# A two-layer graph network with mixer and expert layer: where the adjacency's product with x2 is made

### Which function is being tuned?

```python
x = x + _L0_gnn_ref(_layernorm(x), adj, W1, W2, b)      # relu(adj @ f(x) + node @ b)
x = x + _L0_ffn_ref(_layernorm(x)[None], ...)[0]        # slice softmax, hydra mixer on 64 slices, de-slice
x = x + _L1_gnn_ref(_layernorm(x), x2, adj, adj, ...)   # cxin_conv(x, adj) and cxin_conv(x2, adj), merged
x = x + _L1_ffn_ref(_layernorm(x)[None], ...)[0]        # top-2 of 8 experts
...
def _cxin_conv(x, a, eps, W, b):
    ax = a @ x
    h = ax + (1.0 + eps[0]) * ax
    for i in range(3):
        h = relu(h @ W[i].T + b[i])
    return h
```

### What was edited?

The product adj @ x2 leaves pass 2. For output blocks 3 to 7 it is made in pass 1, from the same units as the product with x0. For blocks 0 to 2 the adjacency is streamed once more (48 units) after pass 1: 16 units beside the softmax of the last block, 32 beside the mixer, whose steps are put between the units by number; there every second unit's low part is made on GpSimd. The scaled products stay on chip (`g2r`). The softmax weights are written to DRAM block by block and read back, double-buffered, for the de-slicing, which makes room for x2's parts. In pass 2 the layers of a block run one block later, as before, and its router two blocks later; single rows of the routing's scatter are spread over slots. The loops over blocks, once hardware loops, are written out.

```diff
+HX = 3
+P2 = NB + HX
...
+    swd = nc.dram_tensor("scratch_slices", (NB, P, HB * BW), F32).ap()
...
-                [("sw_t", [P, HB, N], F32)],
...
+                [("g2r", [P, N], F32), ("swb", [P, 2, HB, BW], F32)],
...
-            if (u % 4 == 3) != (which is nc.gpsimd):
+            on_pool = u % 2 == 1 if NB <= blk < P2 else u % 4 == 3
+            if on_pool != (which is nc.gpsimd):
...
+            def spill(b):
+                sp.wait_ge(sem("swt_ok"), TB * (b + 1))
+                if b > 0:
+                    sp.wait_ge(sem("sw_out"), 16 * b)
+                sp.dma_start(swd[b], swb[:, b % 2].rearrange("p h n -> p (h n)")).then_inc(sem("sw_out"), 16)
+
+            def reload(b):
+                sp.dma_start(swb[:, b % 2].rearrange("p h n -> p (h n)"), swd[b]).then_inc(sem(f"sw_in{b % 2}"), 16)
...
+            for t in range(HX * NU):
+                if t == 6:
+                    spill(NB - 2)
+                    sp.wait_ge(sem("unit_used"), NU * NB)
...
+                if t == NU + 14:
+                    sp.wait_ge(sem("sw_out"), 16 * NB)
+                    reload(0)
+                    reload(1)
+                blk, u = hole(t)
+                load_unit(sp, blk, blk - NB, u)
+            for u in range(RING):
+                load_unit(sp, P2, 0, u)
+            for b in range(2, NB):
+                sp.wait_ge(sem("out_ps"), b - 1)
+                reload(b)
...
+            def x2_unit(bank, u):
+                s = u % RING
+                for j in range(UJ):
+                    jt = u * UJ + j
+                    last = mm3(ps[:, bank, :], x2h[:, jt, :], x2l[:, jt, :], ah[:, s, j * BW:(j + 1) * BW],
+                               al[:, s, j * BW:(j + 1) * BW], jt == 0, jt == NT - 1)
+                return last
...
+                    if ib >= HX:
+                        if u == 0 and ib == HX:
+                            pe.wait_ge(sem("x2_rest"), 4)
+                        if u == 0 and ib > HX:
+                            pe.wait_ge(sem("g2_ok"), ib - HX)
+                        last = x2_unit(5, u)
                     last.then_inc(sem("unit_used"), 1)
...
+            for t in range(NU):
+                hole_unit(t)
+                post1(t, NB - 1)
...
+            for t in range(NU, HX * NU):
+                mixer_pe(t)
+                hole_unit(t)
             mixer_after(pe, "msl")
...
-                        mh, ml = ah[:, s, j * BW:(j + 1) * BW], al[:, s, j * BW:(j + 1) * BW]
-                        mm3(ps[:, ib % 2, :], x2h[:, jt, :], x2l[:, jt, :], mh, ml, jt == 0, jt == NT - 1)
-                        last = mm3(ps[:, 2 + ib % 2, :], xnh[:, jt, :], xnl[:, jt, :], mh, ml, jt == 0, jt == NT - 1)
+                        last = mm3(ps[:, 2 + ib % 2, :], xnh[:, jt, :], xnl[:, jt, :], ah[:, s, j * BW:(j + 1) * BW],
+                                   al[:, s, j * BW:(j + 1) * BW], jt == 0, jt == NT - 1)
                     last.then_inc(sem("unit_used"), 1)
-                    if not first:
-                        post2(u, ib - 1)
+                    post2(u, ib)
                     if u == 7:
                         expert_bias(ib)
...
+            def post2(slot, ib):
+                if 1 <= ib <= NB:
+                    layers(slot, ib - 1)
+                if ib >= 2:
+                    router(slot, ib - 2)
...
+            for ib in (NB, NB + 1):
+                for slot in range(NU):
+                    post2(slot, ib)
```

More of the change, by code:

```diff
@@ L350, in _ @@
             for u in range(RING, NU):
+                if u == 8:
+                    sp.wait_ge(sem("x0_rest"), NT)
+                    load(g2r[:].rearrange("p (t d) -> p t d", t=NT), A["x2"].rearrange("(t p) d -> p t d", p=P), "x2_in")
                 load_unit(sp, 0, 0, u)
-            with sp.Fori(1, NB) as ib:
+            for ib in range(1, NB):
                 for u in range(NU):
+                    if u == 6 and ib >= 2:
+                        spill(ib - 2)
                     load_unit(sp, ib, ib, u)
-            sp.wait_ge(sem("unit_used"), NU * NB)
@@ L374, in store_weights @@
                 sp.dma_start(wt[e], wst[:].bitcast(F32)).then_inc(sem("wt_stored"), 16)
-            def second(blk, ib, begin=0):
-                for u in range(begin, NU):
-                    load_unit(sp, blk, ib, u)
+            sp.wait_ge(sem("out_ps"), NB)
+            load(mlp[:], A["mlpw"], "mlp_in")
+            for ib in range(NB):
+                for u in range(RING if ib == 0 else 0, NU):
+                    load_unit(sp, P2 + ib, ib, u)
                     if u == 5:
-                        if not isinstance(ib, int) or ib > 0:
+                        if ib == 0:
+                            sp.wait_ge(sem("xn_rest"), NB)
+                            sp.wait_ge(sem("res2_ok"), NB)
+                        else:
                             sp.wait_ge(sem("m1_rest"), ib)
@@ L562, in pass1 @@
                         post1(u, ib - 1)
[L564 to L576, removed]
@@ L628, in _ @@
+            for t in range(NU, HX * NU):
+                mixer_pe(t)
+                hole_unit(t)
             mixer_after(pe, "msl")
             def deslice(b, par):
-                if not isinstance(b, int) or b >= 2:
+                if b >= 2:
                     pe.wait_ge(sem("x2_ok"), b - 1)
+                if b == 1:
+                    pe.wait_ge(sem("g2_ok"), NB)
+                pe.wait_ge(sem(f"sw_in{par}"), 16 * (b // 2 + 1))
                 for hb in range(HB):
-                    last = nc.tensor.matmul(ps[:, par, :], msl[:, hb * D:(hb + 1) * D], sw_t[:, hb, bass.ts(b, BW)],
+                    last = nc.tensor.matmul(ps[:, par, :], msl[:, hb * D:(hb + 1) * D], swb[:, par, hb, :],
@@ L637, in deslice, with x2_transposes @@
                                             start=(hb == 0), stop=(hb == HB - 1))
                 last.then_inc(sem("out_ps"), 1)
[L640 removed]
+            def x2_transposes(b, par):
                 pe.wait_ge(sem("x2_ok"), b + 1)
[L642 removed]
+                if b >= 2:
                     pe.wait_ge(sem("lc_xn"), b - 1)
@@ L712, in expert_bias @@
                 last.then_inc(sem("b1_ps"), 1)
-            def pass2(blk, ib, first):
+            pe.wait_ge(sem("x2_ok"), NB - 1)
+            pe.wait_ge(sem("lc_xn"), NB - 1)
+            for ib in range(NB):
+                if ib == 1:
+                    pe.wait_ge(sem("x2_ok"), NB)
+                    pe.wait_ge(sem("lc_xn"), NB)
+                    pe.wait_ge(sem("mlp_in"), 16)
                 for u in range(NU):
                     s = u % RING
-                    if first:
+                    if ib == 0:
@@ L739, in _ @@
-            with pe.Fori(1, NB) as ib:
-                pass2(ib + NB, ib, False)
-            for slot in range(NU):
-                post2(slot, NB - 1)
+            for ib in (NB, NB + 1):
+                for slot in range(NU):
+                    post2(slot, ib)
             pe.wait_ge(sem("macc_ok"), NB)
@@ L885, in _, with keep_x2 @@
             x0_round(NT - 1, 3)
+            def keep_x2(n, bank, blk, b):
+                act.wait_ge(sem("unit_used"), NU * (blk + 1))
+                act.wait_ge(sem("eps_ok"), 1)
+                nc.scalar.activation(g2r[:, b * BW:(b + 1) * BW], ps[:, bank, :], ACT.Copy, scale=epsb[:, 1:2]).then_inc(sem("g2_ok"), 1)
             def post1(slot, b):
+                if slot == 0 and b >= HX:
+                    keep_x2(b - HX, 5, b, b)
                 if slot == 1:
@@ L902, in post1 @@
                     q = slot - 12
+                    if q == 0 and b >= 2:
+                        act.wait_ge(sem("sw_out"), 16 * (b - 1))
                     act.wait_ge(sem("swt_ps"), TB * b + q + 1)
-                    nc.scalar.activation(sw_t[:, :, bass.ts(b * TB + q, P)],
-                                         ps[:, 5, :].rearrange("p (h n) -> p h n", h=HB), ACT.Copy).then_inc(sem("swt_ok"), 1)
-            def pass1(ib, first, last):
+                    nc.scalar.activation(swb[:, b % 2, :, q * P:(q + 1) * P],
+                                         ps[:, 3 + q % 2, :].rearrange("p (h n) -> p h n", h=HB), ACT.Copy).then_inc(sem("swt_ok"), 1)
@@ L908, in pass1, with x2_round @@
+            def x2_round(j):
+                act.wait_ge(sem("x2_in"), 16)
+                ts = slice(j * NT // 4, (j + 1) * NT // 4)
+                nc.scalar.activation(x2h[:, ts, :], x2raw[:, ts, :], ACT.Copy).then_inc(sem("x2_round"), 1)
+            split_act(act, 0, LEAD - 1)
+            for ib in range(NB):
                 for u in range(NU):
-                    nxt = after(ib, u, LEAD)
-                    if u + LEAD < NU or not last:
-                        split_act(act, *nxt)
@@ L912, in pass1 @@
-                    if not first:
+                    if u == 0 and ib > 0:
                         post1(u, ib - 1)
-            split_act(act, 0, LEAD - 1)
-            pass1(0, True, False)
-            with act.Fori(1, NB - 1) as ib:
```

(187 more changed lines are left out.)

734 lines of the change are left out of this document (390 added, 344 removed).

### Where does the old version spend its time?

The page is one execution under the profiler, slowest core; times in us unless marked ns, Lnnn a source line. Parts: engine busy times, 40 slices in busy tenths (PEclk is TensorE's granted clock), DMA queues, the critical chain, the costliest instruction groups (busy, mean ns, idle before and its releaser), DMA issues.

```text
span 1284.7 us, 17039 instructions
## 1 busy us (share of the span) xinstructions
PE 1092.7 (85%) x4803; PEld 842.1 (66%) x4803; DVE 803.2 (63%) x1874; ACT 618.3 (48%) x1134; POOL 556.8 (43%) x467
## 2 busy tenths in 40 slices
PE   5999878888898968498999999999999981899982
PEld 4777656666676746255877667686868651787861
DVE  4999867776778752646436555363736433777764
ACT  3788655555555531126344434433434320677760
POOL 1877736744666441032223343334243332255561
PEclk9999888898989986678999999899999995899995
DMA  7920276666666651013655555545455411677745
GB/s 253 424 116 0 94 256 223 197 209 197 209 214 211 197 170 54 0 66 120 208 192 197 171 185 171 197 159 185 164 196 201 149 59 36 222 245 241 247 157 205
DMA packets 65950, 224.78 MB, mean 175 GB/s; under 512 B 12177, under 2 KB 13873, under 8 KB 59634
## 3 DMA queue, kind: packets, MB, share of 16 engines
q1 hardware_dynamic: 60338, 211.82, 48.5%
q0 software_dynamic: 4992, 10.36, 2.3%
q10 hardware_dynamic: 576, 2.10, 0.4%
HBM read 185.80 MB, written 38.45 MB: 175 GB/s over the span
## 4 chain that ended last, share of the span: by engine, by line
PE 43%; DVE 19%; issue 15%; POOL 14%; DMA 4%; ACT 3%; SPq 0%; DVEq 0%; POOLq 0%; ACTq 0%
PE ps L258 11%; PE ps L260 10%; PE ps L259 10%; POOL scratch_slots L1712 4%; POOL t_al L247 3%; DVE t_al L247 3%; POOL scratch_y L1736 3%; POOL t_lg L1645 2%; DVE t_acc L1159 2%; ACT t_ah L239 2%; PE ps L636 2%; DMA t_raw<-in_adjt 2%; PE ps L546 1%; DVE t_rt L1432 1%; POOL t_lg L1650 1%
## 5 line engine op out<-in xcount | busy, mean ns | idle before, releaser
L247 DVE TENSOR_TENSOR t_al<-t_raw,t_ah 128x1024 fp32r<-128x1024 f32 x192 | 261.6, 1370 | 204.2 <-ACT t_ah L239 203.9
L239 ACT ACTIVATE t_ah<-t_raw 128x1024 fp32r<-128x1024 f32 x256 | 267.8, 1055 | 244.8 <-PE ps L260 207.8
L247 POOL TENSOR_TENSOR t_al<-t_raw,t_ah 128x1024 fp32r<-128x1024 f32 x64 | 164.1, 2564 | 310.5 <-ACT t_ah L239 310.3
L258 PE MATMUL ps<-t_ah,t_x2h 128*128 128x512 f32 x256 | 115.4, 451 | 21.3 <-POOL t_al L247 18.1
L258 PE MATMUL ps<-t_ah,t_x0h 128*128 128x512 f32 x256 | 124.3, 486 | 9.9 <-DVE t_al L247 5.5
L1736 POOL DMA_INDIRECT scratch_y<-t_yo,t_idx x92 | 88.9, 966 | 82.4 <-ACT t_yo L1047 60.8
L259 PE MATMUL ps<-t_al,t_x0h 128*128 128x512 f32 x256 | 107.6, 420 | 0.0
L1712 POOL DMA_INDIRECT scratch_slots<-t_xs,t_sli x64 | 66.7, 1042 | 94.3 <-DVE t_sli L1487 77.3
L260 PE MATMUL ps<-t_ah,t_x0l 128*128 128x512 f32 x256 | 107.5, 420 | 0.0
L260 PE MATMUL ps<-t_ah,t_x2l 128*128 128x512 f32 x256 | 102.4, 400 | 0.0
L258 PE MATMUL ps<-t_ah,t_xnh 128*128 128x512 f32 x256 | 102.2, 399 | 0.0
(11 more groups left out here) (329 smaller groups left out, 2359.8 us busy)
## 6 DMA issues: line engine op xcount, KB each, us to landing
t_raw<-in_adjt SPq DMA_DIRECT2D x256, 512.0 KB, 3.9
t_wbuf<-scratch_weights SPq DMA_DIRECT2D x23, 1028.0 KB, 5.2
scratch_slots<-t_zi SPq DMA_DIRECT2D x16, 1056.0 KB, 25.4
scratch_weights<-t_wst SPq DMA_DIRECT2D x8, 1028.0 KB, 5.8
t_xr<-scratch_slots SPq DMA_DIRECT2D x23, 264.0 KB, 4.8
t_hin<-in_hin SPq DMA_DIRECT2D x1, 2336.0 KB
t_res<-in_xt SPq DMA_DIRECT2D x1, 2048.0 KB, 18.1
t_m1raw<-in_m SPq DMA_DIRECT2D x8, 256.0 KB, 5.9
```

What stands on the lines that cost most here:

```text
L239: nc.scalar.activation(ah[:, s, :], raw[:, s, :], ACT.Copy).then_inc(sem("rounded"), 1)
L247: which.tensor_tensor(al[:, s, :], raw[:, s, :], ah[:, s, :].bitcast(F32), ALU.subtract).then_inc(lo_sem(u), 1)
L258: nc.tensor.matmul(o, wh, mh, start=start, stop=False)
```

### What were the times without the change?

| | |
|---|---|
| median of three runs | 1283.18 us (1283.1 to 1287.53) |
| profiled execution, its own time and its span | 1286.5 and 1284.7 us |
| busy TensorE / VectorE / ScalarE / GpSimd | 1092.7 / 803.2 / 618.3 / 556.8 us |
| granted clock of TensorE, mean | 0.907 |
| moved by DMA | 224.78 MB, 175 GB/s |
| pass 1 about | 151 to 475 us |
| last softmax, mixer, de-slicing and norm | 475 to 592 us |
| pass 2 about | 592 to 1047 us |
| last layers and router | 1050 to 1096 us |
| experts, sum and output | 1096 to 1285 us |

### Faster or slower?

Slower: a run takes 0.71% more time than it did.

The changed kernel takes 1292.3 us as a median of 20 runs (1282.32 to 1301.33) against 1284.19 us before (1279.42 to 1287.53): ratio 1.0071, 95% interval 1.005 to 1.0092. It is slower by 0.7%; 1270 us had been forecast. The median lies inside the stated range of 1235 to 1303 us, but on the other side of the kernel before.

What follows compares the result with a forecast made beforehand. TensorE was taken to bound pass 2; moving adj @ x2 out was to give 85 + 37 + 8 - 142 = -12, or 1270 us, between 1235 and 1303; faster 0.58, same 0.15, slower 0.27.

Steps and rivals of the forecast that it cites:

- pass 1 +85: Pass 1: five of eight blocks also make adj @ x2, going from 41 to 58 us each, +85 us.
- the middle (last softmax to norm) +37: Last softmax to norm: one block beside softmax 40 us, two beside mixer 80, norm 34; 154 against 117, +37.
- tail +8: After pass 2 (46 us before): the last router runs alone after a shared round, +8 us.
- pass 2 -142: Pass 2: without 96 x2 matmuls a block falls from 58 to 40 us, the pass from 455 to 313, -142.
- The rival named for the slower side: Middle: transfers at 206 GB/s take 155 us, norm 34 more; +72 in place of +37, 1305 us; slower 0.27.
- the floor at 40 as in pass 1: Pass 2: a block needs 36 us of TensorE, but was expected to take 40 us, as in pass 1.

### Why was the prediction wrong?

The forecast was 1270 us from the sum of four terms: pass 1 +85, the middle (last softmax to norm) +37, tail +8, pass 2 -142. The kernel became slower instead, 1292.3 against 1284.19 us (ratio 1.0071, interval 1.005 to 1.0092). In the two profiled executions the terms were +75.7, +56.2, -1.6 and -128.9. The middle and pass 2 came out 19 and 13 us worse than forecast, pass 1 and the tail 9 and 10 us better; that these errors partly cancel is luck.

**Main cause.** Three blocks of adj @ x2 were put beside the last softmax and the mixer, where TensorE had been idle for 34 of 90 us and at a mean clock of 0.64, but for them the adjacency is streamed a third time, and that stream isn't hidden. The stretch from pass 1's end to the mixer's end grew from 89.9 to 140.5 us. With five of six of those matmuls left out it still took 140.0 us; with all matmuls and without the stream 94.7. So 288 matmuls cost 4.8 us there, and leaving out the stream saved 45.8. Without it the kernel took 1245.06 us in one run, against the changed kernel's median of 1292.3. With the mixer freed of the stream and its two blocks made in pass 1, the kernel took 1285.84 us against 1286.36 before (ratio 0.9998, interval 0.9973 to 1.0023): the slowdown was gone.

**The middle: the step that failed.** The prediction held that one block beside the softmax takes 40 us, as a block of pass 1 does, two beside the mixer 80, the norm behind 34, against 117 before: +37. Measured were 50.5, 90.0 and 39.7 us, and 124.0 before between the same instructions: +56. It looked for idle time of TensorE and found it, rightly, but priced the stream as if the steps of softmax and mixer stood beside it. They stand in one order with it on each engine. The trace has the mixer's step on VectorE wait behind a unit's low part, the low part behind ScalarE's rounding, and the rounding until TensorE, itself between the mixer's steps, has freed a buffer (45.0 us of such waits in 140). TensorE waited for low parts for only 2.1 us. That this order is the mechanism is read from the trace; the runs show only that the stream as a whole costs the time. Two further parts weren't tried alone: the ten loads for the mixer ahead of the units, through which the first 18 us of the chain run, and the choice of GpSimd for every second low part. Why the norm took 39.7 us is open.

**The rival named for the slower side**, transfers at 206 GB/s bounding the middle (+72, 1305 us), pointed at the right stretch, but transfers filled the queues only in its first 18 us (328 GB/s, DMA share 0.98). In the rest the middle moved 188 to 212 GB/s at DMA shares of 0.57 to 0.60, while pass 2 without low parts moved 308 GB/s.

**Pass 2: -142 forecast, -129 measured.** Its 96 matmuls per block left, some 176 us in all at 0.23 us each, but six of its blocks took 40.5 to 43.3 us, the one without a router 35.5, and the first 42.0 from the last de-sliced block on. The forecast had put the floor at 40 as in pass 1, and its sum leaves some 33 for the first block. The reason given was right in kind: TensorE no longer bounds the blocks. Left without loads the last seven blocks took 256.6 and not 285.7 us, left without low parts 231.4, of which TensorE was busy 222 at clock 1.00. So the low parts, with what stands behind them, cost 54 us by that run. Some 14 us of the 285.7 on the chain of waits is one small multiplication on VectorE that waits for GpSimd's low part; without the low parts it took 0.16 us every time.

**Pass 1: +85 forecast, +75.7 measured, with two errors that cancel.** A block with both products takes 53.5 us and not 58. The 58 was that of a block of pass 2, with 55 us of TensorE busy, layers and router included, at clock 0.97; in pass 1 TensorE is busy throughout at clock 1.00. Five blocks cost 63 and not 85. But block 0 ends 12.9 us later, which had no term. x2's load, 2 MB in rows of 512 bytes, holds up the units behind it (ScalarE waited 8.57 us for one of them), and while GpSimd makes x2's low parts, six of VectorE's take 2.8 us each; with x2 later three in a row took 1.25 each. Moved one block later the cost moved along (block 0 4.9 us earlier, blocks 1 and 2 together 6.3 us longer).

**Tail: +8 forecast, -1.6 measured** to the end of the span. The first tile of the experts marks its parts, in the chains of waits before and after:

```profile
1095.71 1.12 PE ps L754 x4
```

```profile
1100.14 1.11 PE ps L825 x4
```

From the end of pass 2 to there it took 49.2 us before and 50.6 after: the last router standing alone cost 1.4 us there and not 8. The experts and the output, for which the forecast had no term, took 3.0 us less; why is open.

The stage times come from single profiled executions, whose spans differ by 1.4 us; the medians differ by 8.1. In which stage the other runs lose the rest stays open.

### What carries over to other kernels?

Idle time of one engine is room only for work whose inputs are there: before moving matmuls into a hole, count what feeds them (load, rounding, splitting, buffers) in the same stretch, and price it by the pace of the nearest stretch that is fed in the same way. Read that stretch's order too: a step that stands behind a unit's low part on its engine inherits that unit's waits. When a bounding engine is relieved by 22 us a block, read how far the next limit lies: here the fall stopped after 16 us. An experiment pair that takes away the work and then its feeding tells within two runs which of them has to be made cheaper, if the clock is read along with the times. A queue that waits for buffers doesn't tell which link of the ring is slow: with the low parts cut to 8 columns it still waited for them for 167 us of 231.

### What did the runs show of the hardware?

A small VectorE instruction with two operands in SBUF waits out a whole GpSimd instruction. In pass 2 of the changed kernel GpSimd made a low part from 792.67 us on:

```profile
792.67 2.37 POOL L262 TENSOR_TENSOR t_al<-t_raw,t_ah 128x1024 fp32r<-128x1024 f32 x1 [8.20 <-ACT t_ah L253]
```

and VectorE's multiplication of 4 columns, which else takes 0.16 us, lasted until its end:

```profile
792.60 0.16 DVE L319 SCALAR_TENSOR_TENSOR t_rs<-t_r 128x4 f32<-128x4 f32 x1
792.79 2.27 DVE L1512 TENSOR_TENSOR t_r<-t_rs 128x4 f32<-128x4 f32 x1
795.09 0.16 DVE L1514 TENSOR_TENSOR t_r<-t_r,t_mv 128x4 f32<-128x4 f32 x1
```

It did so in seven of its eight executions, each begun 0.1 us after such a low part; the eighth had none beside it and took 0.16 us. In the run with 8 columns per low part all eight took 0.16. The two lines give shortest, median and longest in ns:

```profile
L1512 DVE TENSOR_TENSOR t_r<-t_rs x8: 161/2274/2278, 792.8 to 1066.2; 128x4 f32<-128x4 f32 x8
```

```profile
L1513 DVE TENSOR_TENSOR t_r<-t_rs x8: 161/162/164, 796.5 to 1017.5; 128x4 f32<-128x4 f32 x8
```

The Trainium skill, "GPSIMD Engine Reference", 1. Specifications, says that GpSimd's SBUF interfaces are shared with VectorE and that VectorE's instructions with two SBUF inputs contend; the trace agrees, and shows the wait to be 2.27 us for an instruction of 0.16.

TensorE's clock follows its work. At 1.00, the higher of its two levels (2.4 GHz), matmuls of 512 columns followed each other every 0.23 us in the chain of waits, at the lower level (1.2 GHz) every 0.43 us. The mean was 1.00 in the 100 us of softmax, mixer and product without the stream, where it was busy throughout, against 0.56 for the mixer alone in the kernel before and 0.83 to 0.90 with the stream. That is part of why 288 added matmuls cost only 4.8 us there. At 0.23 us each they are 66 us; before, TensorE was busy 55.6 of 89.9 us at clock 0.64, so 34 us were idle, and by an estimate from these figures some 27 us came from the faster clock.
